# A three-block decoder on one core: the slot tables of the instruction order replaced

**Profile.** One profiled execution on the slowest core, in us unless ns is written; L12 is line 12 of the kernel. 1 busy time (PEld: TensorE's weight loads), 2 busy tenths in 40 slices (PEclk: granted clock), 3 DMA queues, 4 the chain that ended last, 5 costly groups with the idle time before them and its releaser, 6 DMA issues.

```text
span 1241.1 us, 27089 instructions
## 1 busy us (share of the span) xinstructions
PE 1112.1 (90%) x11540; PEld 848.5 (68%) x11540; DVE 979.9 (79%) x1217; ACT 731.2 (59%) x1725; POOL 15.0 (1%) x31
## 2 busy tenths in 40 slices
PE   8867588999999999999899989999999979998886
PEld 6655356776677677767676767767777757776675
DVE  2399978899899998999899979998898988725222
ACT  3436432876577655876477657765677646444443
POOL 4000000000000000000000000000000000000000
PEclk9778576999999999999899989999999999999998
DMA  6633413112110412041112201031104110000000
GB/s 200 194 121 103 144 60 119 36 42 97 44 60 2 138 35 69 3 137 35 35 37 81 91 10 60 11 129 44 52 2 138 35 60 2 2 1 10 2 1 10
DMA packets 52791, 76.08 MB, mean 61 GB/s; under 512 B 13696, under 2 KB 37504, under 8 KB 52672
## 3 DMA queue, kind: packets, MB, share of 16 engines
q1 hardware_dynamic: 51968, 73.81, 18.7%
q0 software_dynamic: 704, 0.56, 0.2%
HBM read 62.55 MB, written 10.75 MB: 59 GB/s over the span
## 4 chain that ended last, share of the span: by engine, by line
PE 54%; DVE 17%; ACT 8%; issue 4%; DVEq 0%; ACTq 0%
PE ps L630 6%; PE heads L640 6%; PE ps L708 5%; PE ps L701 5%; PE heads L669 4%; DVE ring L1052 4%; DVE mx L1152 4%; PE heads L661 3%; PE ps L611 3%; PE ps L500 3%; PE ps L533 2%; PE ps L557 2%; DVE ring L1061 1%; DVE ring L1045 1%; PE ps L686 1%
## 5 line engine op out<-in xcount | busy, mean ns | idle before, releaser
L1052 DVE TENSOR_TENSOR_SCAN ring<-dec,ring 128x1024 f32<-128x1024 f32 x128 | 292.0, 2281 | 1.1 <-ACT dec L834 1.1
L834 ACT ACTIVATE dec<-dts,a_neg 128x254 f32<-128x254 f32 x512 | 218.3, 499 | 13.9 <-DVE ring L1052 9.8
L1152 DVE TENSOR_REDUCE mx<-heads 128x16 f32<-128x2048 f32 x48 | 109.5, 2282 | 60.7 <-PE heads L661 60.2
L1061 DVE TENSOR_TENSOR ring<-ring,cs 128x1024 f32<-128x1024 f32 x128 | 156.0, 1218 | 1.7 <-DVE fb L979 0.2
L1045 DVE TENSOR_TENSOR ring<-dtus,bs 128x1024 f32<-128x1024 f32 x128 | 155.0, 1216 | 2.3 <-DMA dtus<-th 1.4
L907 ACT ACTIVATE pr<-heads 128x512 f32<-128x512 f32 x192 | 99.1, 603 | 44.2 <-PE heads L674 44.2
L533 PE MATMUL ps<-ring,fold 128*32 128x256 f32 x1024 | 88.6, 413 | 25.7 <-DVE ring L1061 25.5
L701 PE MATMUL ps<-node,we_f 128*128 128x256 f32 x384 | 102.3, 413 | 0.0
L708 PE MATMUL ps<-aT,wo_f 128*128 128x256 f32 x384 | 93.0, 385 | 7.0 <-DVE aT L1161 7.0
L630 PE MATMUL ps<-node,wq_f 128*128 128x256 f32 x384 | 95.0, 390 | 3.4 <-ACT node L922 3.4
L640 PE MATMUL heads<-wv_f,node 128*128 128x256 f32 x384 | 93.7, 387 | 0.0
(11 more groups left out here) (177 smaller groups left out, 1785.5 us busy)
## 6 DMA issues: line engine op xcount, KB each, us to landing
dts<-dt_rows SPq DMA_DIRECT2D x31, 512.0 KB, 4.8
dtus<-dt_rows SPq DMA_DIRECT2D x31, 512.0 KB, 5.3
node<-in_w_edgeT SPq DMA_DIRECT2D x18, 256.0 KB, 3.7
bs<-bc_rows SPq DMA_DIRECT2D x32, 128.0 KB, 5.8
cs<-bc_rows SPq DMA_DIRECT2D x32, 128.0 KB, 5.6
dt_rows<-dt SPq DMA_DIRECT2D x32, 128.0 KB, 2.4
dt_rows<-th SPq DMA_DIRECT2D x32, 128.0 KB, 2.5
xin<-in_x SPq DMA_DIRECT2D x8, 256.0 KB, 3.0
```

Of the source, the lines that this page charges most:

```text
L834: last = fn(dec[k % 2][:, blk, :, 1:L], dts[c % 2][:, blk, :].rearrange("p (b t) -> p b t", b=GB)[:, :, 1:L], ACT.Exp, scale=a_neg[:, c, b ...
L1052: v.tensor_tensor_scan(states, dec[k % 2][:].rearrange("p k b t -> p (k b t)"), states, 0.0, ALU.mult, ALU.add).then_inc(sig["state"], 1)
L1061: v.tensor_tensor(states[:], states[:], cs[:, q:q + 1, :].broadcast_to([P, BLKS, T]), ALU.mult).then_inc(sig["outflow"], 1)
L1152: v.tensor_reduce(mx[:].rearrange("p (h s) -> p h s", h=HPC)[:, :, 0:STEPS], heads[:].rearrange("p h (s k) -> p h s k", s=STEPS), AX.X, AL ...
```

**Old kernel.**

| | before |
|---|---|
| median of 3 runs | 1242.57 us (1236.33 to 1242.85) |
| profiled execution | 1243.0 us |
| its span | 1241.1 us |
| PE busy | 1112.1 us (90%) |
| DVE busy | 979.9 us (79%) |
| ACT busy | 731.2 us (59%) |
| mean granted PE clock | 0.935 |

**Computes.**

```python
x = x + mamba(layernorm(x))            # in-proj 256->1024, conv of 4, dt/B/C, scan over 128 steps, 16 states x 512 channels
x = x + mlstm(layernorm(x), ctx, ctx)  # 4 gated heads of 64
x = x + node_ffn(layernorm(x))
# node_ffn: a graph of 6 nodes, each an 8-head attention
for c in range(6):
    q = ew[c, 0] * (nodes[in_q] @ We[eq] + be[eq])
    k = ew[c, 1] * (nodes[in_k] @ We[ek] + be[ek])
    v = ew[c, 2] * (nodes[in_v] @ We[ev] + be[ev])
    nodes[c] = act_w[c] * mha(q, k, v, Wq[c], Wk[c], Wv[c], Wo[c]) + q
```

**Patch.** Only numbers in the slot tables change; no instruction, buffer, or semaphore does. Each stream keeps the order of its own steps. Most slots move by up to three. In the gated block of groups 1 to 7 the slots (with the shift) become: ml 0 at 26 (was 25), hs 0 at 47 (48), hv 0 at 49 (50), hs 1 at 50 (51), norm at 60 (59). hs 3 and hv 3, the last scores and values, stand together at slot 58 in both tables, behind the last node's max and ahead of its score. For group 0 the gated block moves one or two slots ahead. Preparation steps 0, 1 and 2 (the first node's weights) come to stand ahead of the third in-projection quarter of group 0; before, step 0 stood between the third and fourth quarters and steps 1 and 2 behind the fourth. The matmuls of zeros are spread anew, the last two of them into the first group's scan.

```diff
--- before.py
+++ after.py
@@ -95,19 +95,19 @@
 X0_STEPS += X_STEPS[-3:]
 P_STEPS = [("p", "prep", n) for n in range(3 * NODES)]
 
-A_AT = [-101, -70, -69, -67, -66, -64, -60, -59, -56, -45, -42]
-U_AT = [-39, -39, -39, -39, -36, -34, -32, -32, -32, -32, -32, -32, -32, -28, -27, -25, -25, -25, -25, -25, -23,
-        -23, -23, -22, -22, -21, -20, -19, -19, -19, -17, -17, -17, -16, -16, -14, -14, -14, -13, -12, -11, -5,
-        -4, -4, -4, -3, -3, -2, -2, -1, 0, 0, 0, 1, 1, 1, 2, 3, 6, 6, 6, 6, 9, 9, 9, 9, 9, 9, 10, 10, 10, 11,
-        11, 13, 13, 13, 13, 13, 14, 17, 20, 20, 21, 21, 22, 22, 22, 22, 22, 22, 22, 22, 25, 27, 27, 27, 27, 28,
-        28, 30, 30, 32, 32, 32, 33, 33, 35, 35]
-X_AT = [24, 37, 40, 42, 45, 47, 49, 50, 53, 55, 56, 57, 57, 58, 63, 64]
-P_AT = [-393, -392, -392, -352, -342, -192, -83, -81, -73, -63, -51, -33, -24, -21, -17, -8, 0, 1]
-
-
-A_SH = [-261, -7, 2, 2, 2, 2, 2, 2]
+A_AT = [-101, -70, -69, -68, -65, -64, -59, -59, -56, -45, -42]
+U_AT = [-42, -41, -41, -39, -38, -37, -32, -32, -32, -32, -32, -32, -29, -29, -26, -26, -26, -26, -26, -26, -24,
+        -22, -22, -22, -22, -22, -21, -20, -20, -19, -19, -18, -18, -16, -13, -13, -13, -13, -12, -12, -11, -11,
+        -4, -4, -4, -3, -3, -2, 1, 1, 1, 1, 1, 2, 2, 2, 2, 2, 4, 5, 6, 6, 9, 9, 9, 9, 9, 10, 10, 10, 10, 10, 10,
+        13, 13, 13, 13, 14, 15, 16, 16, 20, 20, 22, 22, 22, 22, 22, 22, 22, 22, 23, 25, 25, 25, 27, 27, 28, 28,
+        29, 29, 31, 31, 33, 33, 33, 35, 35]
+X_AT = [25, 37, 40, 42, 45, 46, 48, 49, 53, 55, 56, 57, 57, 59, 63, 64]
+P_AT = [-484, -482, -482, -430, -395, -188, -88, -82, -77, -71, -63, -37, -24, -23, -20, -10, -7, -4]
+
+
+A_SH = [-349, -7, 2, 2, 2, 2, 2, 2]
 U_SH = [-10, 1, 1, 1, 1, 1, 1, 1]
-X_SH = [1, 1, 1, 1, 1, 1, 1, 1]
+X_SH = [0, 1, 1, 1, 1, 1, 1, 1]
 AT = (("a", A_STEPS, A_AT, A_SH), ("u", U_STEPS, U_AT, U_SH), ("x", X_STEPS, X_AT, X_SH))
 
 ORDER = [(FSLOTS * g + n, 0, g, n, step) for g in range(NG) for n, step in enumerate(F_STEPS)]
@@ -118,8 +118,8 @@
 
 WARM_FIRST = 10
 W_STEPS = [("w", "warm", n) for n in range(24)]
-W_AT = [-381, -341, -318, -286, -254, -231, -231, -223, -223, -218, -218, -218, -216, -216, -216, -216, -213,
-        -213, -205, -199, -187, -165, -146, -136]
+W_AT = [-467, -406, -405, -349, -335, -309, -294, -269, -268, -247, -222, -219, -219, -219, -219, -219, -219,
+        -219, -219, -219, -210, -181, -103, -98]
 ORDER += [(at, 5, 0, n, step) for n, (step, at) in enumerate(zip(W_STEPS, W_AT))]
 ORDER = [(step, g) for _, _, g, _, step in sorted(ORDER)]
 
```

**Outcome.** The kernel now needs 1.8% more time.

The kernel after takes 1262.47 us (median; 1257.29 to 1268.58) against 1242.67 us before: a ratio of 1.0182, 95% interval 1.0141 to 1.0224. It is slower by some 20 us, outside the predicted range of 1220 to 1259 us. The profiled execution, the quickest of its four, took 1257.29 us with a span of 1255.2 us (1241.1 before).

The account below looks back on a forecast made before the run. The prediction took TensorE to bound the steady stretch and VectorE the first group's scan alone. About 1.96 us lost to preparation and 4 us regained in the first gated block gave 2 us less: 1240 us, between 1220 and 1259.

Parts of the forecast that it names:

- the steady groups would cost nothing: Steady groups: new slots take no work away, last values' wait stays, and heads moved earlier gain about nothing.
- one costly wait per group: Steady groups, last values: 1.33 us wait for VectorE, 9.7 us over 8 groups, stays because VectorE still does last max first.
- moving the heads gains about nothing: Gated block of the steady groups: heads that move earlier wait for nothing before the change, so about no gain.
- one fall per group, tied to one place: Steady groups: behind the last values' wait the clock falls, and eight edge matmuls take 3.35 us instead of 2.00.
- 3.3 us a time: Steady groups: cost of one clock fall, from edge matmuls and their neighbours at the lower clock.
- preparation ahead of the third quarter: Start: puts the convolution's second half and that quarter behind preparation, about 1.96 us more on the first group's path.
- 4 us back from the first gated block: First gated block: several VectorE steps pass ahead of a scan or next group's feed, estimated to give back 4 us.
- all 25.5 us of the scan sums' waits into the first scan: First scan: scan sums wait 25.5 us for VectorE in 10 pieces, where an order on TensorE cannot help.
- The rival named: Seven steady groups: moved entry step makes TensorE wait, clock falls once more, about 3.3 us each, 1265 us; chance of slower 0.28.
- The 1216 us for the other way: Steady groups: were the present clock fall to go, the same arithmetic gives 1216 us; chance of faster 0.37.

**Why the prediction was wrong.**

**The cause.** Under the new slots the same instructions take longer in the steady groups, because TensorE's clock falls more often there and TensorE waits a little more. From the first keys of the first group to those of the last the kernel after took 933.0 us in one profile and 935.4 us in another, the kernel before 920.1 us in its one profile. That is 12.9 and 15.3 us of the 14.1 and 19.1 us between the spans; the start up to the first keys is 2.3 and 4.2 us longer. Half clock took 29.8 and 30.8 us of the steady groups (the time of a stretch times the share of the clock not granted) against 21.0 us, in 13 and 15 falls against 8. TensorE's waits there were 64.2 and 65.5 us against 60.7. Over five executions of the kernel after and seven of the kernel before the span times the granted clock has a median of 1167.9 us against 1159.6 us, and the rest 93.3 us against 79.3 us; in the profiles more than half of this rest stands ahead of the first keys, where TensorE stands waiting for part of the time (48.6 us in the kernel before). In the steady groups the half clock goes with the scan table: it took 31.6 us with the new scan table alone in the kernel before, and 17.3 us with the old one in the kernel after, where TensorE's waits grew to 78.7 us instead.

**The step that failed: the steady groups would cost nothing.** The prediction saw one costly wait per group, 1.33 us ahead of the last values, and held that moving the heads gains about nothing, since they waited for nothing. The 1.33 us wait did stay, 9.7 us in all. But moved steps made others wait. In the steady groups the first head's scores, now ahead of the fifth keys, wait 0.67 us for ScalarE (4.0 us in all, none before), the in-projection 0.99 us in four groups (0.22 us in five before), the queries 3.9 us in all where they waited 0.6. Undoing two moves, of a scan sum and of the first head's scores, took the first two of these waits away, and ten moved scan slots alone brought the one of the in-projection: a step without a wait was at the same time the work that covered a neighbour's wait. The prediction looked at the moved step and not at the pair whose gap it filled. These waits are not the whole loss, though: with the two moves undone the first head's values waited 1.99 us instead and the kernel took 1278.9 us.

**The clock was taken as one fall per group, tied to one place.** In the kernel before six of the eight falls of the steady groups stand at the last values. In the kernel after it is seven of 13 (six of 15 in the second profile). The others stand behind the first head's scores (eight key matmuls in 3.56 us instead of 2.00), behind the dt matmuls (2.99 us) and at the border of two groups (3.58 us):

```profile
487.90 3.58 PE L611 MATMUL heads<-node,wk_f 128*128 128x256 f32 x8
```

The dt matmuls wait 1.01 us in both kernels, and at 530 us of the kernel before nothing falls behind that wait: it is not the wait alone that decides. With that wait taken away by issuing the two dt halves apart, a node's scores waited 1.43 us instead, the time stayed at 1265.6 us, and half clock took 92.9 us. A fall was also put too high: the prediction reckoned with 3.3 us a time, and 21.0 us over 8 falls are 2.6 us.

**The start: two terms near, one missing.** The prediction put preparation ahead of the third quarter at about 2 us, and the first scan began 2.5 us later (61.72 us on VectorE, 59.17 before); that this came out near was partly luck, as TensorE waits 2.25 us there for the weights of the preparation, which the prediction did not count. It estimated 4 us back from the first gated block. From that block's output projection to the first keys 59.1 us went by, 62.3 before, so 3.2 us came back, but not all by the new order. From the first to the last head's scores it took 14.1 us instead of 16.9, and 2.2 us were lost on the rest of the way. The projection itself took 2.6 us less, as it met the full clock (granted 1.00, and 0.58 in the kernel before). Its line before and after:

```profile
152.13 6.29 PE L557 MATMUL ps<-wout,gate 128*128 128x256 f32 x16 [0.73 <-issue]
```

```profile
157.64 3.69 PE L557 MATMUL ps<-wout,gate 128*128 128x256 f32 x16 [0.73 <-issue]
```

What the prediction missed is the scan between them, 3 us longer. It had put all 25.5 us of the scan sums' waits into the first scan (8 of the 10 waits with 21.8 us stand there) and said that an order on TensorE cannot help in it. It can harm: in the new order some scan sums stand so late that VectorE waits for them. The group of the feeds in the profile's list, before and after (busy, mean ns, idle before them and what ended it):

```profile
L1045 DVE TENSOR_TENSOR ring<-dtus,bs 128x1024 f32<-128x1024 f32 x128 | 155.0, 1216 | 2.3 <-DMA dtus<-th 1.4
```

```profile
L1045 DVE TENSOR_TENSOR ring<-dtus,bs 128x1024 f32<-128x1024 f32 x128 | 155.1, 1217 | 10.4 <-PE ps L533 8.5
```

Two of these waits lie in the first scan, on the path that sets the start:

```profile
95.21 1.23 DVE L1045 TENSOR_TENSOR ring<-dtus,bs 128x1024 f32<-128x1024 f32 x1 [1.74 <-PE ps L533]
...
101.81 1.23 DVE L1045 TENSOR_TENSOR ring<-dtus,bs 128x1024 f32<-128x1024 f32 x1 [1.69 <-PE ps L533]
```

So the start came out 2.3 us longer where 2 us less were forecast.

**The rival named came near in time, but not by its mechanism.** The prediction gave 1265 us for a moved entry step that makes TensorE wait in each steady group and its clock fall once more there. The time was 1262.5 us. Moving ten scan slots alone brings that very wait of 0.99 us and costs 0.55% (1245.4 us), and putting them back in the kernel after gives nothing (1266.4 us). That 1265 us came so close was luck. The range ended at 1259 us, below its own rival. The 1216 us for the other way is not the same arithmetic: seven times 3.3 us taken from 1242.6 us leave 1219.5 us.

**No single table is to blame for the time.** With only the slots of the entry, scan and gated steps changed the kernel took 1254.5 us, with only preparation, zeros and shifts 1257.8 us, with both 1262.5 us. With the scan table alone it took 1263.9 us, with all but the scan table 1271.8 us. The parts do not lose in the same way: in the steady groups TensorE waited 69.0 us with the scan table alone and 78.7 us with all but it (60.7 before), while half clock took 31.6 and 17.3 us (21.0 before). The tables fit each other: with the new preparation slots and the old entry slots the first keys came at 228.9 us, with both new at 216.7 us.

**The falls in the steady groups go with the scan table.** Over all eleven profiles half clock took 29.1 to 31.6 us of the steady groups in the seven with the new scan table, whole or but for one to ten slots, and 17.3 to 24.2 us in the four with the old one, whole or but for ten. The ten slots that were moved by themselves are not what does it: 19.7 us with them moved in the kernel before, 29.7 us with them put back in the kernel after.

**What stays open** is which slots of that table bring the falls, and how. With the new entry, scan and gated slots alone half clock took 80 to 82 us over the whole span in three of four executions, hardly more than before; the fourth, the profiled one, took 90.8 us, 30.7 of them in the steady groups, behind the same steps as in the second profile of the kernel after. Where the other three saved their 10 us no trace shows. With the new preparation, zeros and shifts alone it took 86.5 to 91.8 us; in the profile with 86.5 us 58.9 stood ahead of the first keys and 24.2 in the steady groups, against 55.8 and 21.0. So the start has at most a small part in the steady groups' falls there. That they fall differently because they begin at another moment is only argued.

**What to carry to other kernels.**

When a step is moved within an order that several engines walk, ask not only what it waits for but whose wait it was covering: the price appears at its old neighbours. Split a measured difference into span times granted clock and the rest; the first was stable within 2.5 and 6 us here and follows the waits, while the second differed by 12 us between executions of the kernel after and by 17 us between those of the kernel before. Then look in which stretch the second stands, since not all of it lengthens the time: between two profiles of the kernel after, 5.2 us more of it ahead of the first keys went with a start only 1.9 us longer. Where the tables of an order were set together, parts of a new set under the rest of the old one can cost more than the whole.

**What the runs showed of the hardware.**

In the steady groups the granted clock falls to half at or behind single waits of 0.67 to 1.85 us, in stretches where TensorE is busy for over 90 of 100 us. The same wait with the same instructions behind it is followed by a fall in one group and not in another: behind the 0.67 us wait of the first head's scores the clock fell in one of six groups in one profile of the kernel after, and in three of six in the other. One kernel, unchanged, took 1257 to 1269 us in five executions at granted clocks of 0.922 to 0.931, while the span times the granted clock stayed within 1166.9 to 1169.4 us.
